# The last bias of source-stage node tiles, added by GpSimd in place of a TensorE product

### Which function is being tuned?

```python
x = _layernorm(x + _L0_gnn_ref(x, edge_attr_3, src, dst, W1, b1, W2))      # edge messages, summed by dst
x = _layernorm(x + _L1_gnn_ref(x, edge_index, Wq, bq, Wk, bk, Wv, bv, Ws, bs))

# _L1_gnn_ref, three layers; a node without an incoming edge has agg = 0
h = x
for l in range(3):
    h = agg(h, l) + h @ Ws[l] + bs[l]        # agg: softmax-weighted v[src] over the edges of dst
    if l < 2:
        h = relu(h)
```

### Which lines change?

For 34 node tiles (4 to 37) TensorE no longer issues the bias product. GpSimd adds the bias, loaded once into a new buffer `last_bias`, to `x1` in place: after the first of the four row gathers of an iteration it waits until tile n - 4 has been transposed, adds, and raises `pool_biased`, for which VectorE's `z` of that tile waits. The other tiles keep the product.

```diff
+POOL_BIAS = [bias_step(i) - 4 for i in range(1, NT - 3) if bias_step(i) is not None]
...
+        last_bias = phase("last_bias", [P, D])
...
-                    nc.tensor.matmul(bank[2][:, :].rearrange("p (j f) -> p j f", j=J), parts[:, :],
-                                     bias_rows(LAST_AT, D, J), start=True, stop=False)
+                    biased = t in POOL_BIAS
+                    if not biased:
+                        nc.tensor.matmul(bank[2][:, :].rearrange("p (j f) -> p j f", j=J), parts[:, :],
+                                         bias_rows(LAST_AT, D, J), start=True, stop=False)
                     for j in range(J):
                         mm = nc.tensor.matmul(bank[2][:, j * P:(j + 1) * P], h2T[:, k, j * P:(j + 1) * P], ws_s[:, 2, :],
-                                              start=False, stop=j == J - 1)
+                                              start=biased, stop=biased or j == J - 1)
...
                     dve.wait_ge(pe_z, count(0, i - 6))
+                    if i - 6 in POOL_BIAS:
+                        dve.wait_ge(pool_biased, POOL_BIAS.index(i - 6) + 1)
...
+                    sp.dma_start(last_bias[:, :], bass.AP(bs.tensor, (LAYERS - 1) * D, [[0, P], [1, D]])).then_inc(s_lb, 16)
...
                     rows_in(t, 0, x, src_all, g_in)
+                    if on_node:
+                        m = n - 4
+                        if m == POOL_BIAS[0]:
+                            gp.wait_ge(s_lb, 16)
+                        gp.wait_ge(pe_x1T, count(0, m))
+                        gp.tensor_tensor(x1[:, m % 4], x1[:, m % 4], last_bias[:, :].unsqueeze(1).broadcast_to([P, J, D]), ALU.add
+                                         ).then_inc(pool_biased, 1)
                     gp.wait_ge(s_v[0], (t - 4) * 5 + 4)
                     rows_in(t, 1, x, src_all, g_in)
```

More of the change, by code:

```diff
@@ L95, in node_row, with src_node_of, bias_step @@
     return t * T if not isinstance(t, int) else min(t * T, N_NODES - T)
+def src_node_of(i):
+    return SRC_NODES + sum(src_nodes(k) for k in range(SRC_FIRST, i))
+def bias_step(i):
+    n = src_node_of(i)
+    return n if src_nodes(i) and n >= 8 else None
+POOL_BIAS = [bias_step(i) - 4 for i in range(1, NT - 3) if bias_step(i) is not None]
 def group_of(i, phase):
@@ L637, in gnn_program @@
         s_wt = sem("s_wt")
+        s_lb, pool_biased = sem("s_lb"), sem("pool_biased")
         s_fin = [sem(f"s_fin{k}") for k in range(2)]
```

### What did one profiled run look like?

The page is one execution under the profiler, slowest core; times in us unless marked ns, Lnnn a source line. Parts: engine busy times, 40 slices in busy tenths (PEclk is TensorE's granted clock), DMA queues, the critical chain, the costliest instruction groups (busy, mean ns, idle before and its releaser), DMA issues. The chain is left out here.

```text
span 2319.9 us, 52400 instructions
## 1 busy us (share of the span) xinstructions
PE 2078.6 (90%) x14280; PEld 1653.3 (71%) x14280; DVE 1997.0 (86%) x9892; ACT 1680.9 (72%) x3960; POOL 1331.2 (57%) x1381
## 2 busy tenths in 40 slices
PE   5899999999999999998998989999998988899981
PEld 4788888887878787676766667665677666677771
DVE  6788888889999999998888798877899988999993
ACT  2688888888788888866556765557776756788882
POOL 3566666640777777256774276771466652255576
PEclk9999999999999999999999999999999989999996
DMA  6887777765666665355887557886555545555562
GB/s 117 156 224 207 208 220 205 219 200 157 178 186 191 184 192 172 120 167 174 253 232 213 167 175 212 245 237 194 149 179 157 160 141 154 147 181 177 172 206 60
DMA packets 563584, 422.64 MB, mean 182 GB/s; under 512 B 82484, under 2 KB 490464, under 8 KB 563295
## 3 DMA queue, kind: packets, MB, share of 16 engines
q1 hardware_dynamic: 518959, 330.25, 49.5%
q0 software_dynamic: 43904, 88.44, 14.6%
q10 hardware_dynamic: 432, 0.60, 0.1%
HBM read 225.91 MB, written 194.74 MB: 181 GB/s over the span
## 5 line engine op out<-in xcount | busy, mean ns | idle before, releaser
L990 POOL DMA_INDIRECT er<-u,slot_rows x588 | 567.3, 965 | 433.0 <-issue 306.3
L466 ACT ACTIVATE ob<-zb,fbias,ri 128x128 f32<-128x128 f32 x784 | 320.7, 482 | 2.9 <-DMA out_rows<-ob 2.9
L1092 POOL DMA_INDIRECT out_rows<-hT,logit_c x196 | 193.6, 988 | 175.1 <-issue 172.6
L1003 POOL DMA_INDIRECT found_rows<-table_d,chunk_i x196 | 185.2, 945 | 185.2 <-ACT r L1444 63.4
L990 POOL DMA_INDIRECT er<-in_x,src_all x196 | 187.7, 958 | 122.2 <-issue 36.1
L743 DVE SCALAR_TENSOR_TENSOR g1T<-bseg,g1T,bank 128x128 f32<-128x128 uint8 x567 | 196.2, 346 | 45.1 <-PE bank L1340 20.4
L990 POOL DMA_INDIRECT er<-in_x,dst_all x196 | 194.7, 993 | 64.0 <-issue 46.5
L558 DVE TENSOR_SCALAR x<-yb,mv,ri 128x128 f32<-128x128 f32 x784 | 223.9, 359 | 0.0
L432 ACT ACTIVATE xT<-bank 128x512 f32<-128x512 f32 x196 | 116.2, 593 | 144.4 <-PE bank L366 140.7
L380 PEld LDWEIGHTS bank<-ws_s,h2T 128*128 128x128 f32 x1568 | 211.1, 195 | 8.9
L393 PE MATMUL bank<-w2a_s,xT 128*128 128x128 f32 x1568 | 211.3, 279 | 0.7 <-DVE ri L539 0.7
(11 more groups left out here) (251 smaller groups left out, 5547.1 us busy)
## 6 DMA issues: line engine op xcount, KB each, us to landing
xr<-in_x SPq DMA_DIRECT2D x196, 256.0 KB
u<-e SPq DMA_DIRECT2D x196, 256.0 KB
out_rows<-ob SPq DMA_DIRECT2D x196, 256.0 KB
hs_d<-er SPq DMA_DIRECT2D x147, 256.0 KB
u<-r SPq DMA_DIRECT2D x98, 256.0 KB, 3.7
hr<-hs_d SPq DMA_DIRECT2D x98, 256.0 KB
bseg<-seg_d SPq DMA_DIRECT2D x147, 128.0 KB
msg_d<-mrow SPq DMA_DIRECT2D x49, 256.0 KB
```

The costliest lines, as they stand in the source:

```text
L466: op = nc.scalar.activation(ob[:, k, j, :], zb[:, u % 4, j, :], ACT.Identity, scale=ri[:, u % 4, 0, j:j + 1], bias=fbias[:, u % 4, j:j + 1])
L990: gp.indirect_dma_start(er[:, t % 4, j, 0:D], None, rows, bass.IndirectOffsetOnAxis(ids[:, t * J + j:t * J + j + 1], 0)).then_inc(done[t % ...
L1003: gp.indirect_dma_start(found_rows[:, k, j, :], None, table_d, bass.IndirectOffsetOnAxis(chunk_i[:, PAIR * r + j:PAIR * r + j + 1], 0)).th ...
L1092: gp.indirect_dma_start(out, bass.IndirectOffsetOnAxis(scat_all[:, t * J + j:t * J + j + 1], 0), hT[:, t * T + j * P:t * T + (j + 1) * P], ...
```

### How fast was the old version?

| | |
|---|---|
| median of three runs | 2319.74 us |
| profiled execution, its own time | 2321.69 us |
| span of the profile | 2319.9 us |
| busy share of the span: TensorE, VectorE, ScalarE, GpSimd | 90%, 86%, 72%, 57% |
| 232 to 348 us (source stage), busy of 116 us: TensorE | 116.0 |
| the same: VectorE, ScalarE, GpSimd | 96.8, 97.4, 71.8 |
| the same: mean granted TensorE clock, DMA share | 1.00, 0.74 |

### What was expected?

The prediction took TensorE to bound the source stage; 34 tiles x 0.1 us kept of 0.22 us gave a 3.4 us gain, with nothing charged for GpSimd's additions, hence 2316.3 us, range 2312 to 2326 us.

### What happened to the run time?

About level: a run takes 0.31% less time than it did.

Eight runs of the changed kernel took 2310.94 to 2318.9 us, median 2313.98 us, beside a median of 2323.0 us for eight runs of the kernel before. The ratio is 0.9969, with a 95% interval of 0.9957 to 0.9980: about 7.2 us less (4.6 to 10.0), some 0.3%. The quotient of the two medians alone would be 0.9961, or 9.0 us, so the size of the gain is known only to a few microseconds from these times. The forecast was a gain of 3.4 us.

What follows compares the result with a forecast made beforehand.

Steps and rivals of the forecast that it cites:

- the sum: Source stage, 34 node tiles: a gain of about 0.1 us a tile, 3.4 us in all, giving 2316.3 us.
- That TensorE bounds the stage, and that a product is worth the distance to the next start and not its row: Source stage: TensorE busy throughout 232 to 348 us; dropping the bias product frees 0.22 us a tile, in full 7.5 us.
- That only about 0.1 us of the 0.22 would be kept, 3.4 us in all: TensorE after h3: the load on xT awaits ScalarE's eviction, so it comes forward at most 0.16 us, less signal time.
- That GpSimd has room, 1.96 us a tile for an addition of 1 to 1.5 us and its gap: GpSimd, 120 to 450 us: 122.9 us idle around 220 gathers, about 57 us usable, 1.96 us for each of 29 tiles.
- That VectorE should not wait: VectorE in the source stage: it reads the biased rows two node steps later, so no wait for GpSimd's additions.

### Why the gain was twice the forecast

**The main cause.** In the source stage TensorE is the bound (busy for all of the 330 us from 120 to 450 us), and the bias product held it for 0.22 us in each of 34 node tiles. With the product left out and no addition made, TensorE's way through the stage fell from 402.33 to 394.79 us, by 7.54 us, which is 34 x 0.222; the kernel took 0.9965 of its time before (0.9952 to 0.9979). The additions on GpSimd give 1.26 us of that back, once, at the start of the stage; from 120 us on the two kernels take the same 359.13 us to the stage's last edge product. The changed kernel's stretch is 396.05 us, and the kernel takes 0.9969 (0.9957 to 0.9980), about 7.2 us less. Its median of 2313.98 us lies inside the range of 2312 to 2326 us because the range was wide enough to hold the full 7.5 us, not because the sum was right.

**That TensorE bounds the stage, and that a product is worth the distance to the next start and not its row** (0.22, not 0.39 us): right. A node step fell from 9.95 to 9.74 us.

**That only about 0.1 us of the 0.22 would be kept, 3.4 us in all**: this step failed. It left out 4.1 of the 7.5 us, and the 1.26 us that the additions cost, which the sum put at nothing, went the other way. The prediction held that the product after `h3` (the tile's third product) waits for an eviction of xT that ends 0.16 us ahead of its first load. That eviction belongs to the next tile. That product, `y` in the code, reads the xT of tile i - 1, from the other buffer, ready since the step before; the two rows show one name because buffer numbers are left out. With half of the third product left out as well, the load on xT started 0.08 us after the xT eviction had started, which rules the wait out. The row to ask for was a wait: the trace of the kernel before lists no idle time of TensorE ahead of that load in the source stage, and two rows that stand close to each other are no dependence.

**That GpSimd has room, 1.96 us a tile for an addition of 1 to 1.5 us and its gap**: right. The addition takes 1.28 us, and GpSimd's idle time ahead of its gathers, 120 to 450 us, fell from 122.9 to 78.0 us. The Trainium skill, in GPSIMD Engine Reference, section 3.1 Elementwise — side-by-side cycle accounting, gives 4497 ns for an addition of 2048 fp32 elements per partition; a quarter of that, as an estimate, is 1.12 us, somewhat under the 1.28 us measured.

**That VectorE should not wait**: no wait of it for GpSimd is listed, but the prediction did not see that it would be slowed. An addition costs VectorE 0.96 us of busy time (302.65 against 273.79 us for 30 additions). This fell into time in which VectorE stood idle: ahead of `z`, from 120 to 450 us, it idled 30.9 us with the product left out and nothing added, and 12.9 us with the additions. Only at the start of the stage, where VectorE has other work as well, did `z` come late and TensorE wait. With the additions made and the product kept, the stretch grew by 1.29 us and the kernel took 1.0005 of its time (0.9992 to 1.0017). With TensorE relieved of a further 0.44 us a tile, half of the third product, it waited for VectorE and for a ScalarE that waited for VectorE, and of 15 us only 7.0 came.

The product at its full worth would have given a sum of 7.5 us, and the stage gained 6.28. Outside the stage the profiled executions differ by several microseconds of their own: from the stage's last `h1T` product to the end it took 1827.3 us before, 1824.7 us after, and 1833.1 us in the profile with the product left out and nothing added. A change of this size is read from its stage; the time of the kernel alone would hardly tell 3.4 from 7.5 us in a few runs. Each kernel's stage was traced in one execution.

### What carries over to other kernels?

Before a wait goes into a sum, check in the code which tile, or which buffer, each of the two rows belongs to; a pipeline puts several tiles into one step, and a wait that binds shows as idle time in the trace. Work taken from the saturated engine was worth the distance between starts, in full, as long as the others kept their slack. Work given to GpSimd was also charged to VectorE here, so look at VectorE's idle time, not only at GpSimd's, and step by step: in the changed kernel it was the one step in which VectorE had other work that cost time.

### What did the runs show of the hardware?

A GpSimd addition of two SBUF operands, 128 x 512 float32, held up VectorE's operations with two SBUF tensors until it ended: one such operation took 1.41 us beside it and 0.39 us right behind it, and one of only 128 x 4 elements went from 146 to 626 ns on average. `x`, which reads one SBUF tensor and two scalars of a row and writes to SBUF, was held up too: it took up to 2.04 us, against 0.34 us alone. The addition itself took 1.27 to 1.29 us all 34 times. Statistics over one SBUF tensor that ran beside an addition took 271 to 283 ns, and 276 ns on average in the kernel before. `z` and the like, with one operand in PSUM, never ran beside one, so of them these runs show nothing.

The Trainium skill says in SBUF — State Buffer, section Who interferes with whom, that VectorE and GpSimd share a pair of ports, which goes to one of them for a whole instruction, and that a VectorE operation with two SBUF inputs, or in a mode that uses both ports, blocks against GpSimd, while one with a single SBUF input outside those modes does not. By that rule, the trace agrees: 1.41 us against 0.39 us for two SBUF inputs, and 271 to 283 ns beside an addition, against 276 ns, for the statistics with one. In which mode `x` ran the trace does not show.
